# Eleven of 782 gathered tiles of a graph-attention layer fetched by SyncE row by row

### What does this kernel compute?

```python
h = (x @ W).reshape(N, HEADS, F_HEAD)
a_src = jnp.einsum('nhf,hf->nh', h, att_src)
a_dst = jnp.einsum('nhf,hf->nh', h, att_dst)
e = leaky_relu(a_src[src] + a_dst[dst], 0.2)
e_exp = jnp.exp(e - segment_max(e, dst)[dst])
alpha = e_exp / segment_sum(e_exp, dst)[dst]
out = segment_sum(alpha[:, :, None] * h[src], dst)
```

### What does the change do?

In every 64 tiles, one (tile 0 of the ring) is left out of Pool's gathers. SyncE loads 128 source numbers into a row of SBUF, reads eight of them into registers after each lot, and copies each row from the table to a scratch area in HBM (the unused `xa_d`) by a transfer of its own; 16 lots fill a tile's 128 rows. When the lot is free, one transfer moves the 128 rows to the ring. SyncE's loop goes over eight groups instead of two, and Pool's over four instead of two.

```diff
+SPAN, CHUNK = 8, 8
+        row_idx = sb("row_idx", [1, P], I32)
+        rows_d = xa_d.rearrange("n f -> (n f)")[0:2 * P * ROW].rearrange("(k p f) -> k p f", k=2, p=P)
@@ SyncE
+            def row_indices(m):
+                sp.dma_start(row_idx[:], src[bass.ds(BODY * P * 4 * m + BODY * P * 6, P)].rearrange("(a e) -> a e", a=1)).then_inc(row_idx_in, 16)
+
+            def rows_by_one(m, k, v, j):
+                if v == 0 and j == 0:
+                    sp.wait_ge(row_idx_in, 16 * m + 16)
+                    settle(sp)
+                a = CHUNK * (4 * v + j)
+                rows = nc.values_load_multi_w_load_instructions(
+                    row_idx[0:1, a:a + CHUNK], engines=[mybir.EngineType.SP], min_val=0, max_val=N - 1,
...
+                for e, row in enumerate(rows):
+                    sp.dma_start(rows_d[k, a + e:a + e + 1, :], table[bass.ds(row, 1), :]).then_inc(row_put[k][v], 16)
+
+            def rows_to_lot(turns, k):
+                for v in range(4):
+                    sp.wait_ge(row_put[k][v], 64 * CHUNK * turns)
+                sp.dma_start(gath[:, 0, :], rows_d[k, :, :]).then_inc(row_in, 16)
+
-            def lots(g, h, more=True):
+            def lots(g, h, v, filled, filling, singles, of_0, more=True):
                 last = steps_of_lots(4 * g - 4, 4)
                 for j in range(4):
                     sp.wait_ge(weighed, last[j])
                     sp.sem_inc(lot_free, 1)
-                    sp.wait_ge(got[(j + 2) % 4], QUAD * 16 * g + (QUAD * 16 if j >= 2 else 0))
+                    if filled is not None and j == 0:
+                        rows_to_lot(*filled)
+                    sp.wait_ge(got[(j + 2) % 4], of_0 if j == 2 else QUAD * 16 * g + (QUAD * 16 if j >= 2 else 0))
+                    if filled is not None and j == 2:
+                        sp.wait_ge(row_in, 16 * singles)
                     sp.sem_inc(arrived, 1)
                     if j == 1 and more:
                         stage(g + 1, 1 - h)
+                    if filling is not None:
+                        rows_by_one(filling, v // 4, v % 4, j)
+                if filling is not None and v % 4 == 3 and not (isinstance(g, int) and g > NG16 - SPAN):
+                    row_indices(filling + 1)
...
-            with sp.Fori(0, NG16 // 2 - 1) as u:
-                lots(2 * u + 1, 1)
-                lots(2 * u + 2, 0)
+            with sp.Fori(1, NG16 // SPAN - 1) as u:
+                for v in range(SPAN):
+                    lots(SPAN * u + 1 + v, (1 + v) % 2, v, (u, 1) if v == 1 else (u + 1, 0) if v == 5 else None, ...
@@ Pool
-            def gathers(g, h, lots=range(4)):
+            def gathers(g, h, lots=range(4), by_row=False):
...
-                    for t in range(QUAD - (PAD_TILES ...
+                    for t in range(int(by_row and j == 0), QUAD - (PAD_TILES ...
...
+            with pool.Fori(1, NG16 // 4 - 1) as u:
+                for v in range(4):
+                    gathers((4 * u + 1 + v, 2 * u + (1 + v) // 2), (1 + v) % 2, by_row=v == 1)
```

More of the change, by code:

```diff
@@ L235, in gps_layer @@
         lot_free, arrived, ads_made = sem("lot_free"), sem("arrived"), sem("ads_made")
+        row_idx_in, row_in, row_put = sem("row_idx_in"), sem("row_in"), [[sem(f"row_put{k}{v}") for v in range(4)] for k in range(2)]
         oh_made, oht_made, ad_made, eu_made, eu_pos, p_made, den_put, weighed, summed = (
@@ L503, in _ @@
                 sp.wait_ge(xn_stored[k], 16 * (2 + (k == 0)))
-            def lots(g, h, more=True):
+            def row_indices(m):
[7 more added lines that the diff above has]
+                    row_idx[0:1, a:a + CHUNK], engines=[mybir.EngineType.SP], min_val=0, max_val=N - 1,
+                    skip_runtime_bounds_check_because="a source is the number of a node")[1]
+                for e, row in enumerate(rows):
[5 more added lines that the diff above has]
+            def lots(g, h, v, filled, filling, singles, of_0, more=True):
                 last = steps_of_lots(4 * g - 4, 4)
@@ L518, in _ @@
                 sp.sem_inc(arrived, 1)
-            with sp.Fori(0, NG16 // 2 - 1) as u:
-                lots(2 * u + 1, 1)
-                lots(2 * u + 2, 0)
-            lots(NG16 - 2, 1)
-            lots(NG16 - 1, 0, more=False)
+            row_indices(0)
+            for v in range(SPAN):
+                lots(1 + v, (1 + v) % 2, v, (1, 0) if v == 5 else None, v // 4, v // 5, QUAD * 16 * (2 + v) - 16 * (v // 5))
+            with sp.Fori(1, NG16 // SPAN - 1) as u:
+                for v in range(SPAN):
+                    lots(SPAN * u + 1 + v, (1 + v) % 2, v, (u, 1) if v == 1 else (u + 1, 0) if v == 5 else None, 2 * u + v // 4, 2 * u + (v + 3) // 4 - 1, (64 * SPAN - 32) * u + 64 * (2 + v) - 16 * ((v + 3) // 4 - 1))
+            for v in range(SPAN):
+                g, m = NG16 - SPAN + v, 2 * (NG16 // SPAN) - 2
+                lots(g, g % 2, v, (m // 2, 1) if v == 1 else (m // 2 + 1, 0) if v == 5 else None, m if v < 4 else None, (g - 2) // 4, QUAD * 16 * (g + 1) - 16 * ((g - 2) // 4), more=g + 1 < NG16)
             for j in range(2, 4):
@@ L666, in gathers @@
                     settle(pool)
-                    for t in range(QUAD - (PAD_TILES if isinstance(g, int) and BODY * g + QUAD * j + QUAD == ET else 0)):
+                    for t in range(int(by_row and j == 0), QUAD - (PAD_TILES if isinstance(g, int) and BODY * g + QUAD * j + QUAD == ET else 0)):
                         pool.indirect_dma_start(out=gath[:, QUAD * j + t, :], out_offset=None, in_=table[:, :],
@@ L678, in _ @@
             gathers(0, 0, range(2, 4))
[L680 to L684, removed]
+            for g in range(1, 5):
+                gathers(g, g % 2)
+            with pool.Fori(1, NG16 // 4 - 1) as u:
+                for v in range(4):
+                    gathers((4 * u + 1 + v, 2 * u + (1 + v) // 2), (1 + v) % 2, by_row=v == 1)
+            for g in range(NG16 - 4, NG16):
+                gathers(g, g % 2, by_row=g == NG16 - 3)
             def add_xa(g):
```

### What does the profiler show before the change?

The page is one execution under the profiler, slowest core; times in us unless marked ns, Lnnn a source line. Parts: engine busy times, 40 slices in busy tenths (PEclk is TensorE's granted clock), DMA queues, the critical chain, the costliest instruction groups (busy, mean ns, idle before and its releaser), DMA issues.

```text
span 1483.8 us, 26978 instructions
## 1 busy us (share of the span) xinstructions
PE 1271.7 (86%) x5880; PEld 934.2 (63%) x5881; DVE 961.8 (65%) x2596; ACT 500.3 (34%) x1443; POOL 933.6 (63%) x1048
## 2 busy tenths in 40 slices
PE   7957677867888788989889999999867999999997
PEld 5735565655666666767667777777624666766765
DVE  7765556656766667877888888888895342342342
ACT  3633223323333333433334334434356112112111
POOL 4767777777777777777777777777583332232331
PEclk9978989999999999999999999999989999999999
DMA  9955565656566665655666666656402000000000
GB/s 282 311 150 148 148 151 151 154 146 151 157 152 155 151 160 132 165 148 154 161 159 154 161 151 167 156 155 169 106 1 64 14 25 18 18 21 17 18 25 17
DMA packets 128188, 183.41 MB, mean 124 GB/s; under 512 B 29347, under 2 KB 102964, under 8 KB 128116
## 3 DMA queue, kind: packets, MB, share of 16 engines
q0 software_dynamic: 37792, 106.28, 28.1%
q10 hardware_dynamic: 48444, 44.82, 12.5%
q1 hardware_dynamic: 41912, 31.87, 7.0%
HBM read 162.78 MB, written 20.51 MB: 124 GB/s over the span
## 4 chain that ended last, share of the span: by engine, by line
PE 39%; POOL 16%; DMA 15%; issue 14%; DVE 12%; DVEq 2%; SPq 1%; ACT 1%; POOLq 0%; ACTq 0%
POOL work L668 14%; DMA work<-table,idx 14%; PE bank L1240 11%; PE bank L1058 9%; PE joint L1250 6%; PE bank L1250 6%; DVE work L1423 3%; PE bank L1140 2%; PE bank L1112 2%; DVE held L1287 1%; PE joint L1048 1%; DVE work L1559 1%; DVE held L1552 1%; DVE work L1276 1%; DVE work L1402 1%
## 5 line engine op out<-in xcount | busy, mean ns | idle before, releaser
L668 POOL DMA_INDIRECT work<-table,idx x782 | 742.4, 949 | 244.4 <-issue 224.8
L1058 PE MATMUL bank<-work 128*128 128x264 f32 x1952 | 508.9, 406 | 29.5 <-DVE work L1423 29.3
L1058 PEld LDWEIGHTS bank<-work 128*128 128x128 f32 x1952 | 375.9, 198 | 109.0 <-issue 46.9
L1423 DVE TENSOR_TENSOR work<-work,bank 128x1024 f32<-128x1024 f32 x244 | 297.1, 1218 | 17.1 <-ACT bank L787 8.5
L785 ACT ACTIVATE work<-work 128x32 f32<-128x32 f32 x244 | 55.9, 229 | 616.9 <-DVE work L1416 612.4
L1048 PE MATMUL joint<-parts,work 128*128 x976 | 118.8, 246 | 125.7 <-ACT work L779 124.7
L1048 PEld LDWEIGHTS joint<-parts,work 128*128 128x128 bf16 x976 | 73.3, 100 | 208.0 <-issue 197.1
L1240 PE MATMUL bank<-held,work 128*128 (+1 forms) x416 | 170.5, 568 | 0.7 <-DVE work L1629 0.7
L945 ACT ACTIVATE work<-bank,work 128x512 f32<-128x512 f32 (+1 forms) x104 | 68.7, 661 | 267.0 <-PE bank L1240 266.5
L1412 DVE TENSOR_TENSOR work<-work,ads 128x32 f32<-128x32 f32 x244 | 46.9, 192 | 150.6 <-SPq L511 140.4
L715 POOL TENSOR_TENSOR work<-work,half 128x1 f32<-128x1 f32 x49 | 35.3, 721 | 171.1 <-DVE work L1657 167.4
(11 more groups left out here) (228 smaller groups left out, 1503.2 us busy)
## 6 DMA issues: line engine op xcount, KB each, us to landing
work<-dst_rows ACTq DMA_DIRECT2D x244, 128.0 KB, 3.5
work<-table,idx POOLq DMA_INDIRECT x782
table<-work SPq DMA_DIRECT2D x12, 528.0 KB, 5.6
xn_d<-held SPq DMA_DIRECT2D x6, 1024.0 KB, 7.8
work<-xn_d ACTq DMA_DIRECT2D x24, 256.0 KB
work<-in_x_dram ACTq DMA_DIRECT2D x24, 256.0 KB
out_dram<-work SPq DMA_DIRECT2D x48, 128.0 KB, 1.7
held<-in_x_dram SPq DMA_DIRECT2D x4, 1024.0 KB, 10.0
```

What stands on the lines that cost most here:

```text
L668: pool.indirect_dma_start(out=gath[:, QUAD * j + t, :], out_offset=None, in_=table[:, :], in_offset=bass.IndirectOffsetOnAxis(ap=idx[:, BO ...
L1058: last = pe.matmul(bank[SUMS[j % 2]][:, 0:ROW], oh[j % 4][:, t, :], wgt[j % 2][:, t, :], start=(t == 0), stop=(t == QUAD - 1))
L1423: dve.tensor_mul(w, h, p_bank(j).unsqueeze(3).broadcast_to([P, QUAD, HEADS, FH])).then_inc(weighed, 1)
```

### How fast was the old version?

| | |
|---|---|
| time, median of 3 runs (lowest, highest) | 1488.51 us (1488.17, 1490.71) |
| the profiled execution: time, span | 1486.04 us, 1483.8 us |
| TensorE busy | 1271.7 us (86%) |
| VectorE (DVE) busy | 961.8 us (65%) |
| Pool busy | 933.6 us (63%) |
| ScalarE busy | 500.3 us (34%) |
| mean granted TensorE clock, share of full speed | 0.961 |

### Did it help?

Change in run time: +47.3%.

The kernel after takes 2193.02 us (median of 4 runs, 2191.06 to 2195.42) against 1489.02 us of the kernel before in the same comparison: a ratio of 1.4728, 95% interval 1.4711 to 1.4746. It is 704 us slower.

The account below looks back on a forecast made before the run. The prediction took Pool's gathers to bound the stage at 1.24 us a tile: 1488.5 us, less 13.6 for 11 tiles, plus 2 given back, makes 1477 us, 8 in 10 between 1471 and 1500 us.

Parts of the forecast that it names:

- Pool's pace and what it saves: Gather stage: Pool sets the pace at 1.24 us a tile, so 11 tiles fewer save 13.6 us.
- SyncE's spare time: SyncE's queue in the gather stage: its waits for gathers and weights leave 4.5 us a lot for added work.
- 2 us in all: Given back on the whole time for late releases of lots and SyncE's longer instruction stream.
- The price of a row: SyncE's queue: 0.25 to 0.35 us a row, 0.1 address, 0.06 register load; 3.3 to 4.1 us a lot.
- The prediction's 0.48 us: Issue time read from the kernel before for transfers with a register in their address, against 0.25 us for small one-row transfers.
- The rival: SyncE paces the gather stage: rows at 0.6 us each, 60 us lost, about 1545 us; chance of slower 0.28.

### Why was the prediction wrong?

**The outcome and its cause.** The forecast was 1477 us; the kernel took 2193.02. The main cause is the time that SyncE needs to issue a one-row transfer from HBM to HBM: 0.724 us, 0.917 us with its address. With eight of them a lot takes 9.05 us of SyncE, and since SyncE also releases the lots and announces the arrivals, the whole stage goes at that pace and not at Pool's 4.95 us. With the transfers left out (the register loads went with them) the kernel took 1476.67 us; with half of them it took 1548.51 us, 0.915 us less for each transfer fewer. With all 1,408 transfers and the loads kept, but rows of 256 numbers sent into SBUF, an issue took 0.225 us and the kernel 1489.34 us (one run, beside 1496.77 us for the kernel before).

**Pool's pace and what it saves: right.** The prediction took Pool as the bound at 1.24 us a tile, and 13.6 us as the worth of 11 tiles. With those 11 tiles taken from Pool and no row transfers, the kernel became 13.1 us faster, and the last gather started at 1052.7 us and not at 1063.9.

**SyncE's spare time: about right, a little too large.** The prediction read 4.5 us a lot from SyncE's waits. With four rows a lot, 3.7 us, and the register loads, 0.75 us, SyncE had 4.4 us more to do. That should just have fitted, but a lot took 5.39 us and Pool waited 88.1 us for it. So SyncE's other steps took 1.0 us a lot, as in the kernel after (9.05 - 8 x 0.917 - 0.75 = 0.96), against (600 - 541.8) / 121 = 0.5 us before the change. The prediction allowed 2 us in all for what the change adds there. At its own price of a row this would have moved little: 4.1 + 1.0 us is about a lot of Pool's.

**The price of a row: the step that failed.** The prediction put an issue at 0.25 to 0.35 us, its address at 0.1 us and its register load at 0.06 us, 0.41 to 0.51 us together, so 3.3 to 4.1 us a lot. Measured are 0.724, 0.19 and 0.09 us (0.75 us for eight), 1.01 us together and 8.1 us a lot, where 4.5 us were to spare. The largest part of the miss is the issue. Its price was read from two small transfers of the kernel before, 0.25 us each, and both go to SBUF. This kernel's rows go from HBM to HBM. With destination SBUF and 256 numbers the issue was 0.225 us, close to those two; to HBM 256 numbers (32 packets) took 0.492 us, 263 (2 packets, as into SBUF) 0.556 us, and 264 (24 packets) 0.724 us. So the destination carries 0.27 us at the same length, or 0.33 us at the same number of packets, and the length of 264 numbers 0.23 or 0.17 us more. The kernel before had two transfers within HBM of its own, 390.6 KB each, and neither issue was as short as 0.25 us:

```profile
6.47 2.48 SPq L450 DMA_DIRECT2D dst_pad<-in_dst_dram  x1
...
28.39 0.50 SPq L450 DMA_DIRECT2D src_pad<-in_src_dram  x1
```

The prediction's 0.48 us for transfers with a register in their address is half of a stretch of two, with the gap between them; the four issues alone took 0.36 to 0.46 us, and they too go to SBUF. In the kernel after the register in the address costs 0.20 us, since with a fixed source row a row took 0.72 us from start to start.

The Trainium skill, DMA: Bandwidth & Descriptors, Why a DMA increments its semaphore by 16 and not by 1, says that a transfer is shared among the largest number of DMA engines up to 16 that divides the slowest dimension (of more than one element) of both its sides. For rows that stay in HBM the traces agree, each part being two packets: 264 numbers give 24, twice 12, 256 give 32, twice 16, and 263, a prime, give 2. For 256 numbers into one partition of SBUF the trace has 2 packets a row, so there the row isn't shared out by its length.

**The rival was named but priced too low.** The prediction's strongest way to the other side was the right mechanism, SyncE pacing the stage, at 0.6 us a row and 0.5 us a lot beside the rows, so 1545 us. Measured are 0.917 us a row and 1.7 us a lot beside them, and it is worth 704 us. The prediction gave "slower" 0.28, though the form that the new transfer has, a row from HBM to HBM, stood in none of the rows it rested on.

The same page of the Trainium skill, Issuing engines are not separate DMA queues, calls the time of a sequencer to start a DMA "usually small relative to the DMA itself". How long one of these 1 KB transfers itself takes no view here shows. But the time to start them wasn't small for the kernel: SyncE's 0.72 us an issue, 1,408 times, is what bounds it, while the DMA engines' share fell from 0.64 to 0.37.

**What stays open.** Why 264 numbers take 0.23 us more to issue than 256, and 263 take 0.06 us more, isn't settled: neither the number of packets nor one part against many orders the three. Nor was a row tried with its source in SBUF and its destination in HBM, so "from HBM to HBM" and "to HBM" aren't told apart for rows. The stores of the output in the kernel after, 128 KB each from SBUF to HBM, hint at the former:

```profile
L587 SPq DMA_DIRECT2D out_dram<-work x48: 332/332/370, 1865.8 to 2179.9; - x48
```

Their 0.332 us, also with an address from a register, is less than any row from HBM to HBM took. They have 128 rows and not one, so this isn't shown.

### What carries over to other kernels?

A transfer that is moved to another engine's queue is paid for there by the issue, not by its bytes: measure the issue in the very form that is planned (both ends, length, register or not) before counting the spare time. An engine that releases buffers for others has a budget per buffer; once it was over it here, every engine went at its pace, so a saving of 13 us was bought with 704 us. Where rows had to be fetched one by one, 256 numbers into SBUF took less than half the issue that the same numbers into HBM took (0.225 against 0.492 us).

### What did the runs show of the hardware?

- SyncE's issue of one row whose source is named by a register: 0.225 us for 256 f32 into SBUF; into HBM 0.492 us for 256 numbers, 0.556 us for 263, 0.724 us for 264. The lowest and the median of each lie within 0.025 us of one another, and the 0.724 us was the same with four transfers a lot as with eight.
- A register in the address of these HBM-to-HBM rows cost 0.20 us: 0.15 us before the issue and 0.05 us in it.
- A load of eight registers from SBUF took SyncE 0.52 to 0.98 us.
- With lots 9.05 us apart and TensorE busy for 61% of the time, its granted clock was 0.76; the 128x264 matmuls took 474 ns and not 406. Without the row transfers the granted clock over the whole run was back at 0.959. The clock goes with the late lots and isn't needed for the loss: 176 lots, each 4.03 us longer in SyncE's queue, come to 709 us, and the stage became 706 us longer.
